# Attention with a prior search for row maxima: search banks handed over in two pairs, output banks copied by VectorE

## The edit

The 34 search batches of four banks become 68 batches of two banks. Both batches of a pair are issued in the same slot, one behind the other. A batch waits for the batch two before it, so each pair of banks is released on its own, and VectorE makes one reduction of two banks for each. The batches of the diagonal blocks take four rows of blocks each instead of eight. The copy of the finished output bank moves from ScalarE to VectorE, with the same waits; it stands in VectorE's program ahead of the search of its slot, and since tiles end at odd pairs and the lag is 4 slots, it falls in odd slots, which have no batch.

```diff
@@ def search_batches():
-    rows = lambda groups: [("rows", g, j) for g in groups for j in range(g)]
+    rows = lambda groups: [("rows", g, j, y) for g in groups for j in range(g) for y in (0, 1)]
...
@@ def batch_slots():
-    return [order[c * len(order) // NBATCH] for c in range(NBATCH)]
+    return [order[c // 2 * 2 * len(order) // NBATCH] for c in range(NBATCH)]
@@ def pe_search(pe, base, c):
-            banks = search_ps
+            banks = search_ps[:, c % 2 * 2:c % 2 * 2 + 2, :]
...
-            if c > 0:
-                pe.wait_ge(search_used, base["chunk"] + c)
+            if c >= 2:
+                pe.wait_ge(search_used, base["chunk"] + (c - 1))
             if kind == "rows":
-                for x in range(TILES):
+                for x in (2 * y, 2 * y + 1):
                     tile = slice(x * D, (x + 1) * D)
-                    mm = nc.tensor.matmul(banks[:, x, :], q_rep[b][tile, g * P:(g + 1) * P],
+                    mm = nc.tensor.matmul(banks[:, x % 2, :], q_rep[b][tile, g * P:(g + 1) * P],
                                           k_rep[b][tile, j * QT:(j + 1) * QT], start=True, stop=True)
@@ def dve_search(dve, base, c):
             if kind == "rows":
-                ins = nc.vector.reduce_max(row_max[:, g * TB:(g + 1) * TB, j], banks[:, :, :], AX.X)
+                lo = g * TB + 2 * y
+                ins = nc.vector.reduce_max(row_max[:, lo:lo + 2, j], banks, AX.X)
...
@@ VectorE's program
+            LAG = PV_LAG + OUT_LAG
+            dve.sem_inc(out_copied, 2)
...
+            def copy_output(it, n):
+
+                head, k = divmod(n, NPAIR)
+                i = PAIRS[k][0]
+                if k < NPAIR - 1 and PAIRS[k + 1][0] == i:
+                    return
+                tile = head * NT + i
+                dve.wait_ge(pv_done, it * NIT + (n + 1 + NP_BUF))
+                dve.wait_ge(out_saved[tile % 2], it * (NT * 16) + (tile // 2 + 1) * 16)
+                nc.vector.tensor_copy(out_sb[:, tile % 2, :], out_ps[tile % 2][:, :]).then_inc(out_copied, 1)
+
             def slot(it, n, last=False):
                 head, k = divmod(n, NPAIR)
                 ahead = searched_in(head, k)
+                if n >= LAG:
+                    copy_output(it, n - LAG)
...
@@ ScalarE's program
                 for x in (0, 1):
                     exp_step(it, n, x)
-                copy_output(it, n - LAG)
```

More of the change, by code:

```diff
@@ L736, in search_batches @@
     early, late = range(HALF_GROUPS), range(HALF_GROUPS, GROUPS)
-    rows = lambda groups: [("rows", g, j) for g in groups for j in range(g)]
-    return rows(early) + [("rest", 0, None)] + rows(late) + [("rest", 1, None)] \
-        + [("diag", g, None) for g in range(NB // (2 * TB))]
+    rows = lambda groups: [("rows", g, j, y) for g in groups for j in range(g) for y in (0, 1)]
+    rest = lambda half: [("rest", half, None, y) for y in (0, 1)]
+    return rows(early) + rest(0) + rows(late) + rest(1) + [("diag", g, None, None) for g in range(GROUPS)]
 PAIRS = score_pairs()
@@ L752 @@
 EARLY_K = T // 2
-LATE_BATCH = BATCHES.index(("rows", HALF_GROUPS, 0))
-DIAG_BATCH = BATCHES.index(("diag", 0, None))
+LATE_BATCH = BATCHES.index(("rows", HALF_GROUPS, 0, 0))
+DIAG_BATCH = BATCHES.index(("diag", 0, None, None))
 BANKS = 2
@@ L914, in pe_search @@
         def pe_search(pe, base, c):
-            kind, g, j = BATCHES[c]
+            kind, g, j, y = BATCHES[c]
             b = base["buffer"]
-            banks = search_ps
+            banks = search_ps[:, c % 2 * 2:c % 2 * 2 + 2, :]
             if c == 0:
@@ L925, in pe_search @@
                 pe.wait_ge(late_loaded[b], base["loads"])
-            if c > 0:
-                pe.wait_ge(search_used, base["chunk"] + c)
+            if c >= 2:
+                pe.wait_ge(search_used, base["chunk"] + (c - 1))
             if kind == "rows":
-                for x in range(TILES):
+                for x in (2 * y, 2 * y + 1):
                     tile = slice(x * D, (x + 1) * D)
-                    mm = nc.tensor.matmul(banks[:, x, :], q_rep[b][tile, g * P:(g + 1) * P],
+                    mm = nc.tensor.matmul(banks[:, x % 2, :], q_rep[b][tile, g * P:(g + 1) * P],
                                           k_rep[b][tile, j * QT:(j + 1) * QT], start=True, stop=True)
             elif kind == "rest":
-                for a in range(HALF_GROUPS):
-                    group = g * HALF_GROUPS + a
+                for a in (0, 1):
+                    group = g * HALF_GROUPS + 2 * y + a
                     for x in (2, 3):
-                        tile, bank, col = slice(x * D, (x + 1) * D), 2 * x - 4 + a // 2, a % 2 * 2 * P
-                        mm = nc.tensor.matmul(banks[:, bank, col:col + 2 * P],
+                        tile = slice(x * D, (x + 1) * D)
+                        mm = nc.tensor.matmul(banks[:, x - 2, a * 2 * P:(a + 1) * 2 * P],
                                               q_rep[b][tile, group * P:(group + 1) * P],
@@ L942, in pe_search @@
             else:
[L943 to L956, removed]
+                for x in range(TB):
+                    r, bank, blocks = g * TB + x, x // 2, 1 + x % 2
+                    col, width = x % 2 * P, blocks * P
+                    for h in HALVES:
+                        nc.tensor.matmul(banks[h:h + 2 * D, bank, col:col + width],
+                                         q_sb[b][0:ROWS, r * P + h:r * P + h + 2 * D],
+                                         k_sb[b][0:ROWS, (r + 1) * P - width:(r + 1) * P],
+                                         start=True, stop=False)
+                    for h in HALVES:
+                        mm = nc.tensor.matmul(banks[h:h + 2 * D, bank, col + width - P:col + width],
+                                              keep["ident16"][:, h:h + 2 * D], keep["mask_qk"][:, :],
+                                              start=False, stop=True)
@@ L965, in dve_search @@
             elif kind == "rest":
[L966 to L969, removed]
-            else:
[L971 to L975, removed]
+                lo = (g * HALF_GROUPS + 2 * y) * TB
@@ new lines, in dve_search @@
+                ins = nc.vector.reduce_max(row_max[:, lo:lo + 2 * TB, REST]
+                                           .rearrange("p (a x) -> p x a", a=2)[:, 2:4, :],
+                                           banks.rearrange("p x (a q) -> p x a q", a=2), AX.X)
+            else:
+                lo = g * TB
+                nc.vector.reduce_max(row_max[:, lo:lo + TB:2, DIAG], banks[:, :, 0:P], AX.X)
+                ins = nc.vector.reduce_max(row_max[:, lo + 1:lo + TB:2, DIAG], banks[:, :, P:3 * P], AX.X)
@@ L1313, in normalised_low @@
                     .then_inc(attn_low, 1)
+            for n in range(LAG):
+                slot(0, n)
             with dve.Fori(0, LAST_IT) as it:
-                for n in range(NIT):
+                for n in range(LAG, NIT + LAG):
                     slot(it, n)
-            for n in range(NPAIR):
+            for n in range(LAG, NPAIR):
                 slot(LAST_IT, n, last=True)
@@ L1334, in _ @@
                     slot(LAST_IT, NPAIR + k, last=True)
+                else:
+                    copy_output(LAST_IT, NPAIR + k - LAG)
                 for u in units_in(k - 2):
@@ L1346, in _ @@
         def _(act):
-            act.sem_inc(out_copied, 2)
             def exp_step(it, n, x):
@@ L1358, in exp_step @@
                                      ACT.Exp, scale=EXP_SCALE).then_inc(exp_done, 1)
[L1360 to L1371, removed]
             def convert_v(b, loads):
@@ L1407, in _ @@
                         exp_step(LAST_IT, n, x)
-                if n < NIT + LAG:
-                    copy_output(LAST_IT, n - LAG)
                 for i in range(NT):
```

## The computation

```python
def _causal_attention(Q, K, V):
    scores = einsum('bhqd,bhkd->bhqk', Q, K) / sqrt(D)
    scores = where(causal, scores, -inf)
    probs = softmax(scores, axis=-1)
    return einsum('bhqk,bhkd->bhqd', probs, V)

xn = _layernorm(x)
fused = einsum('btc,fc->btf', xn, W_attn)      # 4096 x 512 times 512 x 1536
...                                            # heads built from std and low parts
out = _causal_attention(Qf, Kf, V)             # 16 heads, 4096 x 4096 scores
x = x + einsum('btc,oc->bto', out, W_proj) + ffn(xn)
```

## The kernel as it stood

| quantity | value |
|---|---|
| time, median of 3 (lowest to highest) | 2750.01 us (2749.69 to 2755.68) |
| the profiled execution: its time, its span | 2750.61 us, 2748.5 us |
| mean granted TensorE clock | 0.983 |
| TensorE busy | 2568.9 us (93%) |
| VectorE busy | 1685.0 us (61%) |
| ScalarE busy | 1553.6 us (57%) |
| GpSimd busy | 1061.9 us (39%) |

### Its profile

How to read it: one execution, slowest core, us unless ns; L and a number is a source line. 1 busy time by engine, 2 the same in 40 slices (tenths; PEclk the granted TensorE clock), 3 DMA queues, 4 the chain that set the end, 5 groups by cost and what they waited for, 6 DMA issues and landing times.

```text
span 2748.5 us, 54545 instructions
## 1 busy us (share of the span) xinstructions
PE 2568.9 (93%) x19424; PEld 1139.1 (41%) x19424; DVE 1685.0 (61%) x1353; ACT 1553.6 (57%) x2833; POOL 1061.9 (39%) x657
## 2 busy tenths in 40 slices
PE   3899999999996999999999999999999999989898
PEld 1344444444442444344344444444444434434333
DVE  6634434443543766767667667677676676775665
ACT  3522222222222777777777677677677777777443
POOL 0000000000002655556556555555465555555554
PEclk9999999999997999999999999999999999999899
DMA  7310111011015121221221212212212122121554
GB/s 271 107 68 20 48 68 38 26 64 62 2 64 100 61 76 36 59 73 41 66 52 53 72 36 62 71 40 66 56 48 73 36 59 71 43 55 51 178 182 150
DMA packets 168614, 193.01 MB, mean 70 GB/s; under 512 B 93580, under 2 KB 112524, under 8 KB 168364
## 3 DMA queue, kind: packets, MB, share of 16 engines
q1 hardware_dynamic: 164016, 177.84, 22.0%
q10 hardware_dynamic: 4348, 11.69, 1.4%
HBM read 113.67 MB, written 75.43 MB: 69 GB/s over the span
## 4 chain that ended last, share of the span: by engine, by line
PE 55%; issue 4%; ACT 4%; POOL 2%; DVE 2%; DMA 1%; ACTq 0%; SPq 0%; DVEq 0%; POOLq 0%
PE scores_out L1123 18%; PE scores_out L1152 17%; PE scores_out L1164 10%; PE search L931 5%; ACT probs L1357 4%; PE search L949 2%; POOL probs_low L1072 1%; PE scores_out L1128 1%; PE search L954 1%; PE search L1193 1%; PE scores_out L1146 1%; PE search L938 1%; DVE row_max L964 1%; POOL parts L1094 1%; DMA parts<-inverse_scratch 0%
## 5 line engine op out<-in xcount | busy, mean ns | idle before, releaser
L1357 ACT ACTIVATE probs<-scores_out 128x512 f32<-128x512 f32 (+3 forms) x2304 | 1230.5, 560 | 530.0 <-PE scores_out L1123 309.6
L1072 POOL TENSOR_TENSOR probs_low<-probs 128x1024 f16<-128x1024 f32 (+1 forms) x576 | 958.2, 1665 | 801.9 <-ACT probs L1357 801.7
L964 DVE TENSOR_REDUCE row_max<-search 128x4 f32<-128x2048 f32 x420 | 962.9, 2293 | 341.6 <-PE search L931 341.6
L1123 PE MATMUL scores_out<-q_sb,k_sb 97*64 97x512 f16 (+3 forms) x4608 | 819.4, 373 | 84.6 <-ACT probs L1357 38.3
L1152 PE MATMUL scores_out<-probs,v_sb 128*64 128x512 f32 (+1 forms) x2304 | 612.6, 587 | 0.0
L1123 PEld LDWEIGHTS scores_out<-q_sb,k_sb 97*64 97x64 f16 x4608 | 271.3, 108 | 710.9 <-ACT probs L1357 536.8
L337 PE MATMUL gate_up_ps<-xt_part,gate_up 128*128 128x512 f16 x1536 | 341.4, 381 | 5.5 <-ACT gate L435 4.1
L1164 PE MATMUL scores_out<-probs,v_parts 128*64 128x512 bf16 (+2 forms) x2304 | 344.6, 360 | 0.0
L1164 PE MATMUL scores_out<-probs_low,v_parts 128*64 128x512 f16 (+2 forms) x1152 | 230.7, 350 | 0.0
L337 PEld LDWEIGHTS gate_up_ps<-xt_part,gate_up 128*128 128x128 bf16 x1536 | 147.7, 98 | 186.9 <-issue 8.5
L604 DVE SCALAR_TENSOR_TENSOR fuse<-gate_up_ps,up_scale,gate 128x512 f32<-128x512 f32 x96 | 72.1, 751 | 193.7 <-PE gate_up_ps L337 182.8
(11 more groups left out here) (147 smaller groups left out, 1944.8 us busy)
## 6 DMA issues: line engine op xcount, KB each, us to landing
out_scratch<-out_sb SPq DMA_DIRECT2D x120, 256.0 KB
qk_scratch<-qk_part SPq DMA_DIRECT2D x128, 128.0 KB, 2.1
v_scratch<-v_rows SPq DMA_DIRECT2D x32, 512.0 KB, 2.7
v_sb<-v_scratch SPq DMA_DIRECT2D x16, 1024.0 KB, 10.8
attn_part<-qk_scratch SPq DMA_DIRECT2D x30, 512.0 KB
k_sb<-qk_scratch SPq DMA_DIRECT2D x96, 128.0 KB, 2.5
q_sb<-qk_scratch SPq DMA_DIRECT2D x48, 224.0 KB, 3.7
x_sb<-in_x SPq DMA_DIRECT2D x8, 1024.0 KB, 14.6
```

Source lines behind the costliest of these rows:

```text
L964: ins = nc.vector.reduce_max(row_max[:, g * TB:(g + 1) * TB, j], banks[:, :, :], AX.X)
L1072: nc.gpsimd.tensor_tensor(probs_low[:, buf, 0:width], probs[:, n % NP_BUF, 0:width], probs_high[:, n % NP_BUF, 0:width, 1], ALU.subtract)\
L1123: mm = nc.tensor.matmul(bank[h:h + 2 * D, 0:width], k_sb[s][0:ROWS + 1, j * P + h:j * P + h + 2 * D], q_sb[s][0:ROWS + 1, i * QT + q0:(i + ...
L1357: nc.scalar.activation(probs[:, n % NP_BUF, col:col + width], scores[m % BANKS][:, 0:width], ACT.Exp, scale=EXP_SCALE).then_inc(exp_done, 1)
```

## Expected

The prediction took TensorE's own order of work as the bound, with VectorE's ring within about 0.05 us; 13 us (copy) plus 4 (pairs) less 5 (VectorE late) gave about 12 us less, 2738 us, between 2720 and 2762.

## Measured

The kernel needs nearly the same time, 0.42% less.

| kernel | time, median | lowest to highest | ratio to before, 95% interval |
|---|---|---|---|
| before, same runs | 2751.51 us | 2749.69 to 2755.68 | |
| changed | 2738.99 us | 2737.96 to 2740.55 | 0.9958 [0.9947, 0.9969] |

What follows compares the result with a forecast made beforehand.

Steps and rivals of the forecast that it cites:

- TensorE's own order: In the 15 heads that search for a next one, TensorE's order of work bounds the two-slot period of about 2.84 us.
- VectorE's ring: Rival bound in those heads: reduction 2.29 us plus 0.50 to 0.55 us until the next, within about 0.05 us of TensorE's order.
- The copy costs 0.12 us: ScalarE's copy holds back the exponentials, period 2.96 instead of 2.84 us; 7 or 8 copies in 15 heads, 13 to 14 us gained.
- Release in pairs: At tile ends, about 0.05 us gained in each of the 6 or so short periods of a head, 4 us more.
- The copy makes VectorE late: VectorE late by 0.1 to 0.2 us once a tile, at most 0.05 us reaching TensorE: 5 us lost over 110 copies.
- 13 + 4 - 5: Net gain of about 12 us: 13 from moving the copy, 4 from release in pairs, less 5 for VectorE's lateness.
- The way to the slower side: Second pair's wait between side-by-side matmuls costs 0.06 us in some 480 batches, 29 us, ending at 2762 us; chance of slower 0.22.

## Looking back

### Why the prediction was right

The cause of the gain: the copy of an output tile left ScalarE, where it had held back the exponentials. ScalarE has 0.40 us idle in a period of two slots (the time from one batch of the search to the next) and the copy took 0.59 us, so TensorE, which waits for the exponentials through two score banks, got a period of 2.96 instead of 2.84 us. With the copy moved to VectorE and the search left as it was, a head fell from 107.02 to 106.36 us; with the whole change it is 106.34 us. With the copy left on ScalarE and cut from 591 to 172 ns, the rest as before, a head fell to 106.53 us and the kernel to 2741.7 us. Timed side by side the move of the copy alone took 8.4 us off 2750.5 us, and the whole change 9.3 us.

Point by point:

- **TensorE's own order sets the period, not VectorE's ring** (the round in which VectorE reduces a batch and so frees its banks for the next one). Right for the full periods, not for every one: behind the two batches of 256-column matmuls in a head TensorE did wait for VectorE, 0.09 us each, and in the short periods 0.03 us. The argument was one place where the search load came 0.31 us behind the score matmul though VectorE had been done for 0.23 us. With VectorE's 0.68 us copy in a four-bank ring the reductions still began 2.85 and 2.84 us apart, and with the whole change, cutting VectorE's copy from 680 to 156 ns took nothing off (2738.6 against 2739.0 us). The search is 32 rows a matmul, its neighbours 97 rows; a score load came 0.33 us behind a search load, while a product started 0.44 us behind two pairs of score matmuls (1706.39 to 1706.83 in the kernel before), so 0.22 us for a pair. The Trainium skill says in "TensorEngine Tiling (Array Packing)", section "Key Properties", that changing the tiling mode drains TensorE; these 0.1 us on each side of the search agree with it, but no run took the change of mode away, so the cause of the 0.1 us is not shown.
- **The copy costs 0.12 us in each of 7 or 8 tiles of a head, 13 to 14 us.** The 0.12 us was right, the count was not. By the starts of all exponentials, slot by slot, four of eight copies cost 0.12 us, one 0.17 us, and three (in the first, third and last place of a head) nothing. Behind those three ScalarE had more to wait for anyway (behind the first one 0.87 us before its next group), which fits but was not tested. That makes 0.65 us a head and 9.8 us over 15 heads. It was one timeline, read at one copy and carried to all.
- **Release in pairs gives 0.05 us in each short period, 4 us.** This step failed, in size and in place. With the pairs alone the kernel took 2747.1 us and a head was 0.10 us shorter, 1.5 us over 15 heads; beside the moved copy the pairs gave 0.02 us a head. A short period did shrink, from 2.79 to 2.76 us, but the following one grew from 2.85 to 2.93 us, so a short period cost 0.05 us in net: the first pair started early, the four matmuls that run side by side were pulled apart (0.47 instead of 0.40 us), and by the times the second pair had been waiting for its reduction. The gain came from two other places in a head, 0.09 us each, behind the batches of 256-column matmuls: there the next search load had waited for VectorE, and with the pairs it did not.
- **The copy makes VectorE late and 0.05 us a tile reach TensorE, 5 us.** This step failed too: nothing reached it. The copy took 0.68 us, more than the 0.6 us assumed, but it overlaps its neighbours in the trace (2.36 us of reductions from 1706.35 end at 1708.71, the copy begins at 1708.63, the next reduction at 1709.22), so it adds about 0.6 us to a gap of 0.48 to 0.55 us, and TensorE makes the next batch meanwhile; it waits for VectorE's reductions, which by the next search load (1711.61) have caught up.
- **The sum.** 13 + 4 - 5 = 12 us was forecast. The terms read from the traces are 10 us for the copy, 0.3 us (beside the copy) to 1.5 us (alone) for the pairs and 0 for VectorE's lateness, so 10 to 11 us, against 12.5 us between the medians and 9.9 us between the spans. The main term carries the result; that the total fell so close to the forecast is luck in part, as two gains and a cost, all too large, cancelled.
- **The way to the slower side**, a second wait that costs TensorE 0.06 us in each of 480 batches (34 in each of 15 heads are 510), did not come. In the full periods a split batch took as long as a whole one: search load to score load is 0.33 us in the changed kernel (1705.92 to 1706.25) and 0.32 to 0.33 us before. Only in the short periods, some four to a head, did the second wait cost about that much (0.40 instead of 0.33 us).

Open: the pairs alone measured 3.6 us (1.4 to 6.6) below before, of which the heads show 1.5 us. The seven heads that hold the turn of the loop, by their first exponentials, vary from one to the next by more than that within one execution (111.4 to 113.6 us after, 112.4 to 114.7 us before), so no cause was looked for in the rest. Their sum was 792.1 us before, 789.6 us with the pairs alone, and 784.6 to 786.4 us in the six traces in which ScalarE's copy was moved or cut. So the copy may have cost about 1 us in such a head, more than the 0.65 us of the others, but with one trace of the kernel before that is not shown. Which wait made one copy cost 0.17 us was not separated either; it stayed when ScalarE's copy was cut to 172 ns, so the copy's length alone does not make it.

### What to carry to other kernels

A small operation on an engine that is 57% busy can still cost time, when it stands between two links of a ring and is longer than that engine's idle time in one round: compare 0.59 us with 0.40 us, not with 43%. That comparison is not the whole of it: at one place in each head even a copy of 0.17 us still cost what the one of 0.59 us did. Move it to an engine whose round has a gap of about its size at the moment when nobody waits for what it does next. Splitting a buffer so that halves come free earlier brought little here, 0.02 to 0.10 us a head, where both halves are filled by matmuls meant to run side by side; it paid only where the next batch really stood waiting for the release. Before pricing a recurring cost by one place, read it at two or three others.

### What the runs showed of the hardware

- VectorE copied 128x512 fp32 from PSUM to SBUF in 680 ns (156 ns for 8 columns), ScalarE in 591 ns (172 ns for 8 columns).
- Two VectorE reductions of 1024 columns back to back took 2.36 us, with 1.22 us each, against 2.29 us for one of 2048: about 0.08 us of two neighbouring instructions overlap, so the split cost 0.07 us, not 0.15. The Trainium skill gives VectorE, in "VectorE: DVE Perf Modes", section "The TRN2 errata", 120 cycles beside one for each column (in its mode without speed-up) when the source is in PSUM, at 0.96 GHz. By that, an estimate from the page, the copy of 512 columns would take 658 ns; here it took 680 ns.
- Four search matmuls in four row groups, split by a wait that was already met, started as close together as four without it (0.10 us for their loads). A wait not yet met pulled them apart to 0.18 us.
